# A selective-scan and expert layer pipeline: a new order of the work in the first and last bodies

## What was changed

Only the order in which calls are issued changes, and the body in which two of them stand. In bodies -2, -1, 0 and 1 and in the last three (15, 16, 17) the lists of ScalarE, VectorE and TensorE and the order of the banks are new; in bodies 2 and 14 a few calls are moved by a step or two. `steady` is the same. `cast_last` goes from step 21 of body -1 to step 4 of body 0, and `halve_wout` from step 22 to step 9 of body 0. In body -1 the skip projection goes on TensorE from before `d1` to behind the last `d2`. Some of the parts, TensorE's list of body -1, ScalarE's of -2 to 0, and TensorE's of body 17:

```diff
--- before.py
+++ after.py
@@ -347,13 +347,13 @@
                 ("in0", 1, "P", 1, xa_done, 2, 1),
                 ("alog", 7, "P", 1, prep_act, 3, 3),
                 ("in1", 2, "P", 1, xa_done, 2, 2),
+                ("d1", 5, "P", 1, d1_read, 1, 1),
+                ("bc", 0, "P", 1, bc_read, 1, 1),
+                ("sp0", 1, "P", 1, dlt_done, 2, 1),
+                ("sp1", 0, "P", 1, dlt_done, 2, 2),
+                ("d2_0", 6, "P", 1, d2_read, 8, 4),
+                ("d2_1", 7, "P", 1, d2_read, 8, 8),
                 ("skip0", 3, "P", 1, sk_done, 2, 1),
-                ("d1", 5, "P", 1, d1_read, 1, 1),
-                ("sp0", 1, "P", 1, dlt_done, 2, 1),
-                ("bc", 0, "P", 1, bc_read, 1, 1),
...
@@ -840,65 +840,59 @@
                 special = {
                     -1: [
                         (0, "P", lambda: xnorm_turn()),
-                        (4, "P", lambda: in_proj(0, 0)),
-                        (14, "P", lambda: in_proj(0, 1)),
-                        (18, "P", lambda: in_proj(1, 0)),
+                        (3, "P", lambda: in_proj(0, 0)),
+                        (10, "P", lambda: in_proj(0, 1)),
+                        (20, "P", lambda: in_proj(1, 0)),
                         (22, "P", lambda: in_proj(1, 1)),
-                        (23, "P", lambda: skip(q, 0, 0)),
                         (25, "P", lambda: d1(0)),
-                        (27, "P", lambda: bc(0)),
-                        (28, "P", lambda: (d1(1), d2(0))),
+                        (26, "P", lambda: bc(0)),
+                        (27, "P", lambda: d1(1)),
+                        (28, "P", lambda: d2(0)),
                         (29, "P", lambda: bc(1)),
-                        (31, "P", lambda: d2(1)),
+                        (31, "P", lambda: (d2(1), skip(q, 0, 0))),
...
@@ -1397,75 +1388,78 @@
                 ]
                 special = {
                     -2: [
-                        (4, "R", lambda: mean_square(r, 0)),
-                        (7, "R", lambda: mean_square(r, 1)),
-                        (14, "R", lambda: rms_sqrt(r)),
-                        (15, "R", lambda: normalise(r, 0)),
-                        (26, "R", lambda: normalise(r, 1)),
+                        (0, "R", lambda: mean_square(r, 0)),
+                        (1, "R", lambda: mean_square(r, 1)),
+                        (2, "R", lambda: rms_sqrt(r)),
+                        (9, "R", lambda: normalise(r, 0)),
+                        (11, "R", lambda: normalise(r, 1)),
                     ],
                     -1: [
                         (0, "P", lambda: copy_xnT(0)),
-                        (4, "P", lambda: copy_xnT(1)),
-                        (8, "P", lambda: (halve_conv(), exp_alog())),
-                        (9, "P", lambda: (conv_copy(0), conv_scale(0, 0))),
-                        (10, "P", lambda: (conv_scale(0, 1), conv_copy(1))),
-                        (14, "P", lambda: conv_scale(1, 0)),
-                        (16, "P", lambda: conv_scale(1, 1)),
-                        (19, "P", lambda: conv_sig(0)),
-                        (21, "P", lambda: cast_last()),
-                        (22, "P", lambda: conv_sig(1)),
-                        (23, "P", lambda: copy_d1()),
-                        (23, "R", lambda: (mean_square(r, 0), mean_square(r, 1))),
-                        (24, "P", lambda: (softplus_parts(0, 0), softplus_parts(0, 1), softplus_exp(0), copy_bc())),
-                        (26, "P", lambda: (softplus_one(0), softplus_parts(1, 0), softplus_parts(1, 1))),
-                        (27, "P", lambda: softplus_exp(1)),
-                        (28, "P", lambda: (softplus_log(0), softplus_one(1), softplus_log(1))),
-                        (29, "R", lambda: rms_sqrt(r)),
-                        (29, "P", lambda: copy_delta(0)),
-                        (30, "P", lambda: skip_sig(q, qar, 0)),
-                        (31, "P", lambda: copy_delta(1)),
+                        (1, "P", lambda: copy_xnT(1)),
+                        (5, "P", lambda: exp_alog()),
+                        (12, "P", lambda: halve_conv()),
+                        (13, "P", lambda: conv_copy(0)),
+                        (15, "P", lambda: conv_scale(0, 0)),
+                        (16, "P", lambda: (conv_scale(0, 1), conv_copy(1))),
+                        (17, "P", lambda: conv_scale(1, 0)),
+                        (22, "P", lambda: conv_scale(1, 1)),
+                        (23, "P", lambda: conv_sig(0)),
+                        (25, "P", lambda: conv_sig(1)),
+                        (25, "R", lambda: mean_square(r, 0)),
+                        (25, "P", lambda: copy_d1()),
+                        (25, "R", lambda: mean_square(r, 1)),
+                        (25, "P", lambda: (softplus_parts(0, 0), softplus_parts(0, 1))),
+                        (27, "P", lambda: (softplus_exp(0), copy_bc(), softplus_one(0), softplus_parts(1, 0), softplus_parts(1, 1))),
+                        (28, "P", lambda: (softplus_exp(1), softplus_log(0), softplus_one(1), softplus_log(1))),
+                        (28, "R", lambda: rms_sqrt(r)),
+                        (30, "P", lambda: (copy_delta(0), skip_sig(q, qar, 0), copy_delta(1))),
                     ],
                     0: [
                         (0, "S", lambda: weigh_direct(0)),
                         (1, "S", lambda: weigh_direct(1)),
-                        (4, "P", lambda: normalise(q, 0)),
+                        (4, "S", lambda: cast_last()),
+                        (5, "P", lambda: normalise(q, 0)),
                         (6, "P", lambda: normalise(q, 1)),
                         (7, "S", lambda: weigh_direct(2)),
                         (7, "P", lambda: copy_xnT(0)),
-                        (8, "S", lambda: skip_sig(g, par, 1)),
                         (8, "P", lambda: copy_xnT(1)),
+                        (9, "S", lambda: halve_wout()),
                         (10, "P", lambda: (conv_copy(0), conv_scale(0, 0), conv_scale(0, 1))),
-                        (10, "S", lambda: copy_yT(g, 0)),
-                        (13, "R", lambda: (mean_square(r, 0), mean_square(r, 1))),
-                        (15, "R", lambda: rms_sqrt(r)),
-                        (16, "P", lambda: conv_sig(0)),
+                        (11, "R", lambda: mean_square(r, 0)),
+                        (11, "S", lambda: copy_yT(g, 0)),
+                        (12, "R", lambda: mean_square(r, 1)),
+                        (14, "P", lambda: conv_sig(0)),
+                        (15, "S", lambda: skip_sig(g, par, 1)),
                         (16, "S", lambda: weigh_direct(3)),
-                        (19, "P", lambda: conv_copy(1)),
-                        (20, "P", lambda: conv_scale(1, 0)),
-                        (20, "S", lambda: copy_yT(g, 1)),
+                        (18, "P", lambda: conv_copy(1)),
+                        (19, "P", lambda: conv_scale(1, 0)),
                         (20, "P", lambda: conv_scale(1, 1)),
-                        (21, "R", lambda: normalise(r, 0)),
-                        (22, "S", lambda: halve_wout()),
-                        (23, "R", lambda: normalise(r, 1)),
+                        (21, "R", lambda: rms_sqrt(r)),
+                        (22, "S", lambda: copy_yT(g, 1)),
                         (23, "P", lambda: conv_sig(1)),
                         (25, "P", lambda: copy_d1()),
-                        (27, "P", lambda: (softplus_parts(0, 0), softplus_parts(0, 1))),
-                        (28, "P", lambda: (softplus_exp(0), copy_bc())),
+                        (26, "P", lambda: softplus_parts(0, 0)),
+                        (27, "P", lambda: (softplus_parts(0, 1), copy_bc())),
+                        (28, "P", lambda: softplus_exp(0)),
                         (29, "P", lambda: (softplus_one(0), softplus_parts(1, 0))),
...
                     NG + 1: [
-                        (2, "T", lambda: up(e, 0)),
-                        (3, "T", lambda: (gate(e, 2), up(e, 1), gate(e, 3), up(e, 2))),
-                        (4, "T", lambda: hid_turn(e, 0)),
-                        (5, "T", lambda: (up(e, 3), hid_turn(e, 1))),
-                        (6, "T", lambda: (gate(e, 4), down(e, 0, 0), hid_turn(e, 2))),
-                        (11, "T", lambda: up(e, 4)),
-                        (13, "T", lambda: gate(e, 5)),
-                        (14, "T", lambda: (down(e, 0, 1), gate(e, 6))),
-                        (15, "T", lambda: (up(e, 5), down(e, 1, 0))),
-                        (16, "T", lambda: up(e, 6)),
-                        (17, "T", lambda: (down(e, 1, 1), gate(e, 7), down(e, 2, 0), hid_turn(e, 3))),
-                        (18, "T", lambda: down(e, 2, 1)),
-                        (20, "T", lambda: (up(e, 7), down(e, 3, 0), gate(e, 8))),
-                        (21, "T", lambda: (down(e, 3, 1), up(e, 8), hid_turn(e, 4), gate(e, 9), down(e, 4, 0))),
```

(118 more changed lines are left out.)

436 lines of the change are left out of this document (175 added, 261 removed).

## The program it belongs to

```python
x = resid * rsqrt(mean(resid * resid, -1) + eps) * norm_w
skip = x @ W_skip.T
x = silu(conv4(x @ W_in.T) + conv_b)              # 512 channels, 4 taps along the sequence
delta = softplus(x @ W_d1.T @ W_d2.T + b_d2)
Bt, Ct = x @ W_Bm.T, x @ W_Cm.T                   # 16 states
h = exp(d_t * -exp(A_log)) * h + (d_t * x_t) * b_t   # step by step, 256 steps
y = (sum over the states of h * c_t + x * W_D) * silu(skip)
x1 = layernorm(resid + (resid + y @ W_out.T))
# experts, 256 tokens a sequence: 8 routed (hidden 176, top 2 by softmax) and one shared (hidden 352)
h = silu(x1 @ w_gate) * (x1 @ w_up)
out = layernorm(x1 + (combine * h) @ w_down + sigmoid(x1 @ shgate_w) * shared)
```

## The kernel as it stood

| | before |
|---|---|
| time, median of 3 (lowest to highest) | 1225.63 us (1224.28 to 1226.6) |
| the profiled execution: time, span | 1225.0 us, 1223.2 us |
| TensorE matmul busy | 1144.2 us (94%) |
| VectorE busy | 1123.2 us (92%) |
| GpSimd busy | 1106.3 us (90%) |
| ScalarE busy | 1058.8 us (87%) |
| granted TensorE clock, mean | 0.972 |

### One profiled run, no edit

The page is one execution under the profiler, slowest core; times in us unless marked ns, Lnnn a source line. Parts: engine busy times, 40 slices in busy tenths (PEclk is TensorE's granted clock), DMA queues, the critical chain, the costliest instruction groups (busy, mean ns, idle before and its releaser), DMA issues.

```text
span 1223.2 us, 21174 instructions
## 1 busy us (share of the span) xinstructions
PE 1144.2 (94%) x6976; PEld 1005.2 (82%) x6976; DVE 1123.2 (92%) x1950; ACT 1058.8 (87%) x2336; POOL 1106.3 (90%) x662
## 2 busy tenths in 40 slices
PE   5466699999999999999999999999999999999997
PEld 3345589898888889888898989889898988879897
DVE  2889999999999999999999999999999999999842
ACT  5779889999999999999999999999999998897552
POOL 5798989999999999999999999999999999999600
PEclk8768899999999999999999999999999999999999
DMA  7404040220404031140404013040402204040000
GB/s 270 156 0 156 1 140 10 94 72 11 155 10 156 1 120 46 31 135 9 157 1 153 14 53 113 10 157 2 156 10 94 72 11 147 10 148 1 18 9 9
DMA packets 37148, 89.29 MB, mean 73 GB/s; under 512 B 4432, under 2 KB 19248, under 8 KB 37040
## 3 DMA queue, kind: packets, MB, share of 16 engines
q1 hardware_dynamic: 36464, 87.88, 21.7%
q10 hardware_dynamic: 576, 0.08, 0.0%
HBM read 83.22 MB, written 4.72 MB: 72 GB/s over the span
## 4 chain that ended last, share of the span: by engine, by line
PE 41%; ACT 27%; DVE 16%; issue 7%; POOL 4%; DVEq 0%; ACTq 0%; POOLq 0%
ACT dA L1287 11%; PE yT L583 8%; PE ups L719 7%; PE ops L766 6%; PE gps L719 6%; DVE pr L1965 5%; PE work L629 3%; POOL dbx L1709 3%; PE work L613 3%; DVE dA L1965 2%; DVE work L1769 2%; PE work L688 2%; ACT L1287 2%; PE ups L583 2%; ACT dx L1227 2%
## 5 line engine op out<-in xcount | busy, mean ns | idle before, releaser
L1709 POOL TENSOR_TENSOR dbx<-dx,Bb 128x1024 f32<-128x1024 f32 x256 | 611.0, 2387 | 20.8 <-DVE dA L1965 12.8
L1719 POOL TENSOR_TENSOR pr<-pr,Cb 128x512 f32<-128x512 f32 x396 | 505.1, 1298 | 10.9 <-DVE pr L1965 10.7
L1965 DVE TENSOR_TENSOR_SCAN pr<-dA,dbx 128x512 f32<-128x512 f32 x396 | 474.6, 1210 | 3.9 <-ACT dA L1287 2.7
L1287 ACT ACTIVATE dA<-dlt,amat 128x256 f32<-128x256 f32 x1024 | 444.0, 471 | 38.7 <-DVE pr L1977 20.9
L583 PE MATMUL yT<-idn,pr 128*128 128x128 f32 x2048 | 306.3, 280 | 17.5 <-POOL pr L1719 16.9
L583 PEld LDWEIGHTS yT<-idn,pr 128*128 128x128 f32 x2048 | 248.0, 144 | 57.2 <-POOL pr L1719 27.7
L766 PE MATMUL ops<-wdn,hT 128*128 128x256 f32 (+1 forms) x896 | 229.3, 380 | 0.0
L766 PEld LDWEIGHTS ops<-wdn,hT 128*128 128x128 f32 (+1 forms) x896 | 157.9, 190 | 13.1
L1965 DVE TENSOR_TENSOR_SCAN dA<-dA,dbx 128x512 f32<-128x512 f32 x116 | 140.9, 1215 | 4.1 <-ACT dA L1287 3.7
L719 PE MATMUL ups<-wuh,x1Th 128*128 128x352 f32 x300 | 115.7, 386 | 7.6 <-ACT hT L1337 6.0
L719 PE MATMUL gps<-wgh,x1Th 128*128 128x352 f32 x310 | 116.6, 376 | 0.0
(11 more groups left out here) (161 smaller groups left out, 2002.5 us busy)
## 6 DMA issues: line engine op xcount, KB each, us to landing
Bb<-bc_scratch SPq DMA_DIRECT2D x64, 512.0 KB, 6.9
Cb<-bc_scratch SPq DMA_DIRECT2D x64, 512.0 KB, 6.0
xr<-resid_dram SPq DMA_DIRECT2D x16, 256.0 KB, 2.7
x<-resid_dram SPq DMA_DIRECT2D x16, 256.0 KB, 2.6
out_dram<-ob SPq DMA_DIRECT2D x16, 256.0 KB, 4.9
wdn<-w_down_dram SPq DMA_DIRECT2D x1, 1664.0 KB, 14.7
wxin<-w_xin_dram SPq DMA_DIRECT2D x2, 512.0 KB, 6.0
hid<-w_gate_dram SPq DMA_DIRECT2D x1, 880.0 KB, 7.6
```

Source lines behind the costliest of these rows:

```text
L1287: ins = af(dA[m][:, n, :], dlt[:, par, j, :], ACT.Exp, scale=amat[:, j, ns:ns + 1])
L1709: nc.gpsimd.tensor_tensor(dbx[:, c % DRING], dx[:, gpar, j, :].unsqueeze(1).broadcast_to([P, QUAD, L]), Bb[:, qd * QUAD:(qd + 1) * QUAD, : ...
L1719: nc.gpsimd.tensor_tensor(pr[:, k % PR], pr[:, k % PR], Cb[:, n:n + 2, :], ALU.mult)\
L1965: nc.vector.tensor_tensor_scan(states, decays, dbx[:, c % DRING, n:n + 2, :].rearrange("p n t -> p (n t)"), 0.0, mul, add)\
```

## A guess before measuring

The prediction took the kernel as an assembly line with nearly full engines in its middle, leaving room only in fill and drain; 2.5 + 1.5 + 1 = 5 us off 1225.6 gave 1220.6 us, range 1213.5 to 1226.5 us.

## On the chip

The edit saved 0.7% of the run time.

| | before | after |
|---|---|---|
| time, median of 6 (lowest to highest) | 1225.62 us (1222.48 to 1226.62) | 1216.68 us (1215.3 to 1219.1) |
| ratio, 95% interval | | 0.993 (0.9915 to 0.9946) |
| span of the profiled execution | 1223.2 us | 1213.5 us |

The account below looks back on a forecast made before the run.

Parts of the forecast that it names:

- The start: Fill, body -1: without the rounding ahead of it the tanh starts 2.9 us earlier at most; counted as 2.5 us.
- The rounding in body 0: ScalarE, body 0: the moved rounding costs 1.67 us there, where ScalarE has room, busy 21.29 of 30 us.
- Body 0: New lists close some of the 2 to 3 us a stretch left open on GpSimd and VectorE; counted as 1.5 us.
- The end: Drain: TensorE has 6 us idle, including the last norm and store; new lists can win about 1 us.
- The strongest way to a slower kernel: Bodies 0, 1 or 15 to 17: a call placed too early stalls an engine; 1229.5 us, slower given 0.08.

Follow-up runs that it names:

- the kernel at 33.1 us: The whole change with TensorE's list and the bank order of body 0 as before; 1218.1 us, ratio 0.9933.
- the kernel at 32.7 us: The whole change with all lists from body 2 on as before; 1216.55 us, ratio 0.992.

## Looking back

### Why the prediction was right, and by how much it was short

The prediction was 1220.6 us, with a gain of 5 us made up of 2.5 us at the start, 1.5 us in body 0 and 1 us at the end. Measured were 1216.68 us, a gain of 8.9 us at a ratio of 0.993 (0.9915 to 0.9946). Direction and range held. The terms were off as follows.

**The main cause.** Two things made the kernel faster: the rounding of the last weight quarter left the chain to the first scan, and body 0, the scan of the first sequence with the work beside it, was reordered so that ScalarE no longer stands for TensorE with the decays of the scan behind it. `dbx` is the input of the scan, which GpSimd makes. With only these two in the old kernel the ratio was 0.9939 (0.9923 to 0.9956), and the time from the first to the last `dbx` 1104.8 us, beside 1109.6 us before and 1104.2 us in the whole change. New lists for bodies 0 and 1, put on top of the moved rounding and the new lists ahead of them, took the time from 1222.17 to 1216.55 us. The other moves ahead of the first scan gained nothing (1222.17 us with them, 1221.05 us with the rounding moved alone). The steady bodies kept their length of 70.2 to 70.6 us, so both gains reached the end whole: the last `dbx` started at 1145.7 us before and 1136.0 us after, 9.7 us earlier.

**The start, forecast 2.5 us: right mechanism, too small.** The step was that the rounding on ScalarE holds the tanh of the second channel half by 2.9 us at most, and with it the projections `d1` and `d2`, their product `dx` and the first `dbx` behind them. With the rounding moved alone the first `dbx` came at 31.4 us in place of 36.1 us. In the changed kernel it came at 31.8 us. There `d1` started 3.0 us earlier, and about 1.9 us more came from shorter matmuls on the same chain: from the start of the second `d1` to the end of the last `d2` the old kernel took from 23.73 to 29.78 + 1.13 = 30.91 us, 7.2 us, the new one from 20.72 to 24.84 + 1.13 = 25.97 us, 5.3 us. Before, the four matmuls of that `d1` took 2.07 us, behind 2.87 us in which TensorE stood idle, and those of the first `d2` again 2.07 us. From 21 to 27 us the granted clock was 0.50, the lower of its two levels, 1.2 GHz. In the changed kernel it was 0.88 from 21 to 24 us and 1.00, which is 2.4 GHz, from 24 to 27 us, and the same four `d2` matmuls took 1.13 us. The prediction took all durations as fixed, and on TensorE they were not. The Trainium skill, "TensorE: Matmul & The Clock Gate", section "What's actually happening", states that a gate ahead of the array lets through a share of the clock's pulses that follows how busy the engine has been; these rows agree, with 2.07 and 1.13 us for the same work. That the missing rounding is what gave the clock back is likely but rests on one profile of the old kernel: in all seven kernels with the rounding moved the first `d2` took 1.13 us, and the stretch from the second `d1` to the last `d2` 4.8 to 5.7 us. The idle time ahead of a matmul alone does not set the clock: in one of the seven TensorE had no idle time ahead of the second `d1`, and it still took 2.08 us. Past that the faster chain met another limit. In five of these seven, the changed kernel among them, what the first `dbx` waited for last was no longer `dx` but the B states, which are written to memory and read back, until 0.7 to 1.8 us after `dx` was done.

**The rounding in body 0, forecast as free: not quite.** The step was that ScalarE has room there. With nothing but the rounding moved, body 0 took 69.3 us in place of 68.3, and the time from the first to the last `dbx` grew from 1109.6 to 1110.7 us. ScalarE had 8.7 us idle in the 30 us that the prediction read, but the scans wait for the order of its list and not for its share of busy time.

**Body 0, forecast 1.5 us: right place, about three times too small.** The prediction read 2 to 3 us of idle time a stretch on VectorE and GpSimd and expected part of it. The new lists took nearly all of it in that stretch (VectorE 29.7 and GpSimd 29.3 of 30 us busy). The whole body, from the first `dbx` to that of the next sequence, went from 68.3 to 64.0 us with GpSimd busy for 61.1 us in both, and against the kernel with the rounding alone (69.3 us) the new lists of body 0 gave 5.0 us (64.3 us). What failed was reading shares of busy time where the waits were to be had. The list of waits names ScalarE's decays as what VectorE stood for, 5.4 us of its 6.8. Ahead of two of these waits, 1.4 and 1.3 us, ScalarE itself waited 2.1 and 2.0 us for TensorE, for the second input projection and for `d1`. With TensorE's old list in body 0 of the changed kernel, `d1` three steps later, the scan's gap of 1.49 us came back and body 0 took 66.9 us, 2.9 us more, of which body 1 made up 1.6. The new lists of ScalarE and VectorE give the other 1.9 us (66.9 us, against 68.8 us with all lists of body 0 old). Their part is less well taken apart. With the gating of the first channel half two steps earlier, which frees the PSUM bank for the second input projection, ScalarE's wait of 2.1 us was gone and the profiled body 0 took 66.1 us, but the ratio to the old kernel, 0.9953, was that of the rounding alone, 0.9954. The longest wait, 2.5 us ahead of the first scan, does not stand behind a wait for TensorE. It was 1.0 us in each of the four kernels with VectorE's new list, where VectorE first gates half of the skip product for 0.69 us (after 0.8 us of waiting for its tanh), and 2.5 us in each of the four with the old one.

**The end, forecast 1 us: nothing.** From the last `dbx` to the end both kernels take 77.5 us, and with all old lists from body 2 on the changed kernel took 1216.55 us. TensorE has 71 us of work in these 77.5 us. The prediction read the 6 us without TensorE in the last 33 us and set 1 us of it down as open to a better order, without a wait in the profile that a list could remove.

**The strongest way to a slower kernel** was a stall in one of the new lists, which would eat the gain at the start and cost 4 us on top (1225.6 + 4 is 1229.6 us, where the prediction wrote 1229.5). No such cost showed: with any new lists the time from the first to the last `dbx` was at most 1110.5 us and the time behind it 77.6 us, against 1109.6 and 77.5 us before, and the rounding alone costs the 1 us between them.

What stays open is how body 0's 5 us divide between the order and TensorE's clock, since in the run with the earlier gating matmuls further on changed their durations too (1.13 us for 1.91), and the runs don't part the two.

### What to carry to other kernels

One-time work such as rounding weights is best tried behind the point from which the pipeline feeds itself: here that took 4.7 us off the start and cost about 1 us later. In a fill phase look for the engine that waits for a product with the critical operation next in its list. Moving the producer can be worth more than the gap that is seen: here the late list brought back a gap of 1.5 us and made its body 2.9 us longer. Where one engine is busy for nine tenths of a drain, as TensorE here for 71 of 77.5 us, expect little of a new order; here it won nothing. And read a small step in the ratios beside the profile: one profiled execution made a step look like 4 us that the times don't show.

### What the runs showed of the hardware

- The fill differs between kernels with the same lists in it. Four kernels with the new lists of bodies -2 and -1 started the first `dbx` at 31.8, 32.4, 32.7 and 33.1 us, and three with the old ones and the rounding moved at 31.4, 32.5 and 32.6 us. So a single profile resolves the head of this kernel to about 1.5 us. TensorE's clock is one part: in the kernel at 33.1 us the second `d1` took 2.08 us, and `dx` came at 32.27 us. The B states are another: they are written to memory and read back, and from the issue of the write to that of the first read took 1.5 to 3.0 us. In the kernel at 32.7 us the granted clock was 1.00 from 18 to 27 us and `dx` started at 30.16 us, earlier than in the one at 31.8 us, and the `dbx` still waited for B:

```profile
28.57 0.34 SPq L560 DMA_DIRECT2D Bb<-bc_scratch  x1
...
32.65 2.35 POOL L1709 TENSOR_TENSOR dbx<-dx,Bb 128x1024 f32<-128x1024 f32 x1 [1.09 <-DMA Bb<-bc_scratch]
```

- A switch of ScalarE's function table cost 1.28 us and no more. In the run with the earlier gating the decay ended at 63.20 + 0.87 = 64.07 us, the load ran from 64.08 to 65.36 us and the root started at 65.38 us. The Trainium skill, "ScalarE: Activation LUTs", section "What ACT_TABLE_LOAD costs", puts a switch at about 2.66 us, 1283 ns of load and about 1380 ns of drain; the load agrees, the drain does not show here.
